# Regrouping the side work of a 27-slot attention loop on one core

### What is the reference?

```python
xn = (x - mu) * rsqrt(var + LN_EPS) * gamma + beta              # x: 32 x 375 x 192
_, idx = top_k(einsum('bnd,d->bn', xn, w) + b[0], int(N * 0.7)) # keep 262 rows
h = take_along_axis(x, idx[..., None], axis=1)

qkv = layernorm(h) @ w_qkv + b_qkv                              # 12 heads of 16
attn = einsum('bhnd,bhmd->bhnm', q * SCALE, k)
attn = softmax(einsum('bhnm,hg->bgnm', attn, w_l) + b_l)
attn = einsum('bhnm,hg->bgnm', attn, w_w) + b_w
h = h + einsum('bhnm,bhmd->bnhd', attn, v) @ w_proj + b_proj

top_w = softmax of the 2 largest of layernorm(h) @ router_w.T   # 8 experts
h = h + sum over e of (silu(xf @ Wg[e].T) * (xf @ Wu[e].T)) @ Wd[e].T * w_e
```

### What was edited?

The order of the side work is changed; the arithmetic is not. The three value products of half a batch go in one slot (20 and 6) instead of in three slots in a row. The eight lifts get slots of their own for the high and the low half; other side work moves by a slot or two, and each pass of the ranking gets its slot. The turned probabilities lag by four slots instead of three, with one more buffer of `prob` and of `wz`. The first norm goes from GpSimd to VectorE. The row numbers of a batch are sent one batch later, in three portions between GpSimd's other work. The prologue is ordered anew: the first batch's scores and scatter go ahead of those of the next two, fills and the head bias are made at other places, and the constants of the routing come after the first lifts.

```diff
-P_RING = 5
-Z_RING = 4
+P_RING = 6
+Z_RING = 5
...
-LAG_T = 3
+LAG_T = 4
...
-        PROJ, N2T, ROUTE, POS = 8, 16, 18, 23
-        HN, HNT, QQ, KK, VV = 0, 1, 3, 5, 10
-        AV = (19, 4)
-        VALUES_OUT = (23, 7)
-        STATS, MEANS, DOTS, WIDE, TURN, RANK = 3, 4, 5, 10, 11, (14, 15, 18)
-        FIRST_HALVES = {1: 1, 2: 5, 3: 8}
+        PROJ, N2T, ROUTE, POS = 9, 17, 19, 24
+        HN, HNT, QQ, KK, VV = 19, 1, 3, 5, 11
+        AV = (20, 6)
+        VALUES_OUT = (23, 8)
+        STATS, MEANS, DOTS, WIDE, TURN, RANK = 3, 4, 5, 11, 13, (14, 15, 16, 17, 18, 18)
...
-        HALF_SLOTS = {(0, 0): 11, (0, 1): 12, (1, 0): 15, (1, 1): 16, (2, 0): 25, (2, 1): 26, (3, 0): RT, (3, 1): RT + 7}
-        assert all(HALF_SLOTS[g, j] >= min(RT, GT * (g + 1)) for g in range(NG) for j in range(2))
-        def halves(b, r, behind, nxt, this, prev):
-            own = [(b, g, j) for (g, j), at in HALF_SLOTS.items() if at + behind == r + RT and this and prev]
-            own += [(b, g, j) for g, at in FIRST_HALVES.items() for j in range(2) if at + behind == r and this and not prev]
-            return own + [(b + 1, g, j) for (g, j), at in HALF_SLOTS.items() if at + behind == r and nxt]
+        HALF_SLOTS = {(0, 0): (7, 9), (0, 1): (9, 11), (1, 0): (20, 21), (1, 1): (20, 22),
+                      (2, 0): (RT + 3, RT + 5), (2, 1): (RT + 3, RT + 7), (3, 0): (RT + 5, RT + 9), (3, 1): (RT + 5, RT + 9)}
+        FIRST_HALVES = {1: (1, 2), 2: (5, 6), 3: (6, 7)}
+        assert all(HALF_SLOTS[g, j][0] >= min(RT, GT * (g + 1)) for g in range(NG) for j in range(2))
+        def halves(b, r, step, nxt, this, prev):
+            own = [(b, g, j) for (g, j), at in HALF_SLOTS.items() if at[step] == r + RT and this and prev]
+            own += [(b, g, j) for g, at in FIRST_HALVES.items() for j in range(2) if at[step] == r and this and not prev]
+            return own + [(b + 1, g, j) for (g, j), at in HALF_SLOTS.items() if at[step] == r and nxt]
         def value_steps(b, r, prev, this):
-            steps = [(bb, p, r - AV[p]) for bb, p, have in ((b, 0, this), (b - 1, 1, prev)) if have]
-            return [(bb, p, s) for bb, p, s in steps if 0 <= s < QUADS]
+            return [(bb, p, s) for bb, p, have in ((b, 0, this), (b - 1, 1, prev)) if have and r == AV[p] for s in range(QUADS)]
...
@@ -574,35 +576,36 @@
...
-            for s in range(AHEAD):
-                sel_score(s)
-            scatter(0)
+            sel_score(0)
             ch.link(pool.memset(qs[:], 0.0))
             ch.link(pool.memset(zsum[:], 1.0))
             ch.link(pool.memset(rz[:], 1.0))
-            ch.link(pool.memset(hres[:], 0.0))
-            ch.link(pool.memset(n2[:], 0.0))
-            ch.link(pool.memset(lg[:], 0.0))
+            scatter(0)
+            pool.sem_inc(prep_ready, 1)
+            for s in range(1, AHEAD):
+                sel_score(s)
             scatter(1)
-            ch.link(pool.memset(ones[:], 1.0))
-            ch.link(pool.affine_select(out=upper[:], in_=ones[0:TILE, 0:TILE], compare_op=ALU.is_gt, fill=0.0,
...
-            pool.sem_inc(prep_ready, 1)
-            scatter(2)
+            def route_consts():
+                ch.link(pool.memset(hres[:], 0.0))
...
+                ch.link(pool.memset(ones[:], 1.0))
...
-            def hn_make(b):
-                wait(pool, hnT_psum, b)
-                wait_apart(pool, x_in_loaded, 32 * b + 32, pool_passed)
-                for t in range(3):
-                    n = SIZES[t]
-                    for to, of in ((slice(0, C), slice(0, C)), (slice(C, DUP), slice(CA, C))):
-                        ins = pool.tensor_scalar(hn[0:n, t, to], x_in[0:n, t, of], x_in[0:n, t, C:C + 1], x_in[0:n, t, C + 1:C + 2],
-                                                 ALU.subtract, ALU.mult)
-                ins.then_inc(hn_ready, 1)
-                pool.wait_ge(hn_ready, b + 1)
...
-            def send_ids(b):
+            def send_ids(b, first, count):
                 wait_apart(pool, slots_ready, b + 1, pool_passed)
-                for t in range(3):
+                for i in range(first, first + count):
+                    t, k = i // 2, i % 2
                     n = SIZES[t]
-                    for k in range(2):
-                        pool.indirect_dma_start(out=who, out_offset=bass.IndirectOffsetOnAxis(ap=slot_u[0:n, k, t:t + 1], axis=0),
-                                                in_=who_out[0:n, k, t, :], in_offset=None).then_inc(ids_sent, 16)
+                    pool.indirect_dma_start(out=who, out_offset=bass.IndirectOffsetOnAxis(ap=slot_u[0:n, k, t:t + 1], axis=0),
+                                            in_=who_out[0:n, k, t, :], in_offset=None).then_inc(ids_sent, 16)
             norm_c = Chain(pool, pool_norm, 7)
             def body(b, odd, prev, this, nxt, nxt2):
+                sent = b >= 2
+                if sent:
+                    send_ids(b - 2, 0, 3)
                 if nxt:
                     pool.wait_ge(qs_ready, b + 2)
                     q_scaled(b + 1, 0)
                     k_again(b + 1, 1 - odd)
                 if b + AHEAD < B:
                     sel_score(b + AHEAD)
+                if sent:
+                    send_ids(b - 2, 3, 2)
                 if nxt:
                     q_scaled(b + 1, 1)
+                if sent:
+                    send_ids(b - 2, 5, 1)
                 if prev:
                     normalize(b - 1)
                 if nxt:
                     q_scaled(b + 1, 2)
                 if this:
                     residual(b)
+                if b + AHEAD < B:
+                    scatter(b + AHEAD)
                 if nxt:
                     q_scaled(b + 1, 3)
-                if nxt2:
-                    hn_make(b + 2)
-                if b + AHEAD < B:
-                    scatter(b + AHEAD)
-                if prev:
-                    if b == 1:
-                        pool.wait_ge(ids_zeroed, 16 * (BLANKS + 2))
-                    send_ids(b - 1)
-            hn_make(0)
+                if b == 1:
+                    pool.wait_ge(ids_zeroed, 16 * (BLANKS + 2))
             pool.wait_ge(w_loaded, 32)
             pool.wait_ge(qs_ready, 1)
             q_scaled(0, 0)
             k_again(0, 0)
             q_scaled(0, 1)
-            hn_make(1)
+            scatter(2)
             for g in range(2, NG):
                 q_scaled(0, g)
+            route_consts()
             later_consts()
             batches_ahead(pool, body)
+            send_ids(B - 1, 0, 6)
...
-            hnT_out(0)
-            q_out(0)
-            k_out(0, 0)
             for row in BL_ROWS:
                 ins = nc.scalar.activation(qh[row:row + 1, 3, :].rearrange("p (r h q) -> p r h q", r=RT, h=H),
                                            blr[row:row + 1, :].unsqueeze(1).unsqueeze(3).to_broadcast([1, RT, H, QT]), ACT.Copy)
             ins.then_inc(bl_hi, 1)
+            hnT_out(0)
+            q_out(0)
+            k_out(0, 0)
             for j in range(2):
                 q_hi(0, 0, j)
...
+                        if b == 1:
+                            pe.wait_ge(consts_ready, 2)
...
-            dve.memset(prob[:], 0.0)
-            dve.memset(qh[CB:CA, 3, :].bitcast(F32), 0.0)
-            ch = Chain(dve, dve_prep, 0)
-            ch.mark(dve.memset(kT[CB:CA, :].bitcast(F32), 0.0))
-            ch.sync()
-            dve.memset(prob[96:128, :, 0:KEEP], 1.0)
-            for parity in range(2):
-                at = (4 * parity + 3) * KEEP
-                for row in BL_ROWS:
-                    ins = dve.memset(kT[row:row + 1, at:at + KEEP].bitcast(F32), 1.0)
-            ins.then_inc(prep_ready, 1)
+            ch.mark(dve.memset(prob[:], 0.0))
...
-                row, own = bank[at][0:NP, 0:N], score[:, s % X_RING, t:t + 1]
-                rank_c.mark(dve.tensor_scalar(junk[:, 0, :], row, own, 0.0, ALU.is_gt, ALU.add, accum_out=above[:, t:t + 1]))
-                rank_c.mark(dve.scalar_tensor_tensor(out=junk[:, 1, :], in0=row, scalar=own, in1=earlier[:, t, :],
-                                                    op0=ALU.is_equal, op1=ALU.mult, accum_out=equal[:, t:t + 1]))
+                rank_c.mark(dve.tensor_scalar(junk[:, 0, :], bank[at][0:NP, 0:N], score[:, s % X_RING, t:t + 1], 0.0, ALU.is_gt, ALU.add,
+                                              accum_out=above[:, t:t + 1]))
+            def count_equal(s, t, at):
+                rank_c.mark(dve.scalar_tensor_tensor(out=junk[:, 1, :], in0=bank[at][0:NP, 0:N], scalar=score[:, s % X_RING, t:t + 1],
+                                                     in1=earlier[:, t, :], op0=ALU.is_equal, op1=ALU.mult, accum_out=equal[:, t:t + 1]))
...
+            def hn_make(b):
+                wait(dve, hnT_psum, b)
+                dve.wait_ge(x_in_loaded, 32 * b + 32)
+                for t in range(3):
+                    n = SIZES[t]
+                    for to, of in ((slice(0, C), slice(0, C)), (slice(C, DUP), slice(CA, C))):
```

(91 more changed lines are left out.)

### What did one profiled run look like?

The page is one execution under the profiler, slowest core; times in us unless marked ns, Lnnn a source line. Parts: engine busy times, 40 slices in busy tenths (PEclk is TensorE's granted clock), DMA queues, the critical chain, the costliest instruction groups (busy, mean ns, idle before and its releaser), DMA issues.

```text
span 2728.8 us, 70483 instructions
## 1 busy us (share of the span) xinstructions
PE 2510.2 (92%) x21633; PEld 2275.8 (83%) x21634; DVE 1566.6 (57%) x5115; ACT 1658.2 (61%) x4906; POOL 1697.2 (62%) x2063
## 2 busy tenths in 40 slices
PE   1799999999999999999999999919999999999998
PEld 1688888888888888888888889818888888888887
DVE  4576777777677777777777775552333333333332
ACT  1677777777787777877777777743333333333333
POOL 5667777777777777777777775434444444444444
PEclk9899999999999999999999999969999999999999
DMA  2111111111111111111111110082222222222222
GB/s 62 34 27 26 30 28 30 32 25 35 26 30 28 31 29 27 34 27 31 27 32 28 24 26 15 19 263 35 38 36 36 36 37 37 35 36 37 37 37 29
DMA packets 124203, 101.73 MB, mean 37 GB/s; under 512 B 48309, under 2 KB 113013, under 8 KB 123826
## 3 DMA queue, kind: packets, MB, share of 16 engines
q0 software_dynamic: 41856, 41.42, 9.2%
q1 hardware_dynamic: 82098, 57.12, 8.6%
HBM read 59.15 MB, written 39.05 MB: 36 GB/s over the span
## 4 chain that ended last, share of the span: by engine, by line
PE 66%; ACT 12%; DVE 9%; issue 6%; POOL 5%; DMA 2%; ACTq 0%; POOLq 0%; SPq 0%; DVEq 0%
PE bank L1146 18%; PE bank L1001 11%; PE bank L1012 10%; PE bank L1162 10%; PE bank L1026 5%; ACT prob L829 4%; PE bank L1036 3%; PE bank L1155 3%; PE bank L979 3%; ACT qh L824 2%; ACT wz L835 2%; DVE parts L1236 2%; POOL n L684 2%; ACT pT L843 2%; DVE qh L1273 2%
## 5 line engine op out<-in xcount | busy, mean ns | idle before, releaser
L1001 PE MATMUL bank<-kT,qh 128*120 128x262 f32 x4320 | 738.5, 301 | 8.0 <-DVE qh L1273 8.0
L1012 PE MATMUL bank<-wz,prob 121*88 121x120 f32 x5184 | 686.4, 268 | 38.4 <-ACT wz L835 33.4
L1012 PEld LDWEIGHTS bank<-wz,prob 121*88 121x88 f32 x5184 | 589.1, 158 | 72.6 <-ACT wz L835 71.4
L1001 PEld LDWEIGHTS bank<-kT,qh 128*120 128x120 f32 x4320 | 573.6, 185 | 42.8 <-issue 42.6
L843 ACT ACTIVATE pT<-bank 88x360 f32<-88x360 f32 (+1 forms) x864 | 400.6, 464 | 322.8 <-PE bank L1012 321.0
L1297 DVE TENSOR_REDUCE nmax<-bank 120x1 f32<-120x262 f32 x864 | 367.3, 425 | 329.0 <-PE bank L1001 320.6
L923 ACT ACTIVATE sg<-bank 128x256 f32<-128x256 f32 x414 | 158.6, 383 | 522.6 <-PE bank L1146 522.6
L1146 PE MATMUL bank<-wgu,x_hi 128*128 x1242 | 465.1, 429 | 1.4 <-DVE x_lo L1519 1.4
L647 POOL TENSOR_TENSOR q_full<-qs,late 128x840 f32<-128x840 f32 (+1 forms) x256 | 401.3, 1589 | 74.6 <-DVE qh L1273 45.6
L829 ACT ACTIVATE prob<-bank,nmax 120x262 f32<-120x262 f32 x864 | 406.4, 470 | 44.4 <-DVE nmax L1297 43.1
L756 POOL DMA_INDIRECT out<-yo,to_row x138 | 220.9, 1601 | 332.6 <-DVE yo L1532 295.3
(11 more groups left out here) (171 smaller groups left out, 3492.4 us busy)
## 6 DMA issues: line engine op xcount, KB each, us to landing
xr<-x SPq DMA_DIRECT2D x32, 281.2 KB
wgu<-WgT SPq DMA_DIRECT2D x8, 768.0 KB, 12.3
wgu<-WuT SPq DMA_DIRECT2D x8, 768.0 KB, 14.5
wd<-WdT SPq DMA_DIRECT2D x1, 4608.0 KB, 29.0
x_in<-xs SPq DMA_DIRECT2D x32, 133.4 KB
x_res<-xs SPq DMA_DIRECT2D x32, 132.0 KB
out<-hres SPq DMA_DIRECT2D x32, 132.0 KB
n_rows<-n SPq DMA_DIRECT2D x32, 132.0 KB
```

The costliest lines, as they stand in the source:

```text
L1001: ins = pe.matmul(score_bank(r)[0:ROWS, 0:KEEP], qh[:, q, ROWS * r:ROWS * r + ROWS], kT[:, (4 * odd + k) * KEEP:(4 * odd + k + 1) * KEEP], ...
L1012: ins = pe.matmul(turned_bank(b, r)[0:TILE, H * n * t:H * n * (t + 1)].rearrange("p (h q) -> p h q", h=H), prob[0:ROWS + 1, (b * RT + r) % ...
```

### What were the times without the change?

| what | value |
|---|---|
| time, median of 3 runs (lowest to highest) | 2725.85 us (2723.56 to 2726.93) |
| the profiled execution: time, span | 2730.56 us, 2728.8 us |
| busy, share of the span: PE, PEld | 92%, 83% |
| busy, share of the span: VectorE, ScalarE, GpSimd | 57%, 61%, 62% |
| PE busy in 0 to 100, 200 to 1500, 1850 to 2728 us | 31.92 of 100, 1237.57 of 1300, 869.84 of 878 us |
| granted TensorE clock over the span | 0.98 |

### Faster or slower?

The kernel now needs 11.7% more time.

The changed kernel takes 3044.63 us (median of 4 runs, 3043.54 to 3045.18) against 2725.1 us: a ratio of 1.1172, 95% interval 1.1152 to 1.1191. The forecast was 2645 us. The profiled execution has a span of 3043.4 us.

What follows compares the result with a forecast made beforehand. No single engine was taken to bound a batch: TensorE paces plain slots, ScalarE's chain those with a lift. 2725.85 less 70 (lifts) and 12 (prologue) gave near 2645 us, range 2595 to 2705 us.

Steps and rivals of the forecast that it cites:

- The moved lifts save 2.2 us a batch, 70 us in all: 32 attention batches: high halves in long TensorE slots recover under half of at most 5.1 us lift delay, 70 us.
- The later row numbers and the norm's move free GpSimd: Attention batches: norm on VectorE and later row numbers free GpSimd, not often on the chain; nothing added.
- The prologue saves 12 us: Prologue: head bias leaves the path (9.5 us), first batch's scatter ahead of other scores saves part; 12 us in all.
- The strongest way to the slower side: Batches: value products delay scores, ScalarE runs dry twice a batch, 1.2 us each; about 2790 us; chance of slower 0.09.

### Why was the prediction wrong?

The main cause of the 319.5 us is that GpSimd's work between a batch's query projection and the second norm of the batch before became longer than TensorE's work for the same slots. GpSimd runs its program in order. That path went from 26.2 to 36.8 us in one batch, while TensorE, in the changed kernel, gets to the norm after 28.3 us; it then stood still for 8.6 us in each batch, and 2.9 us more at the routing step. A lift makes the high half of scaled queries on ScalarE and the low half on VectorE. Moving just the third query group's lifts back to slots 25 and 26 brought 3044.6 us down to 2753.9 us; putting the six transfers of row numbers back as well gave 2725.25 us, the time before.

- **The moved lifts save 2.2 us a batch, 70 us in all: the step that failed.** The prediction priced only where a high half would cost ScalarE less, and put at nothing what the low half does: it gives a buffer of query products back to GpSimd. With two buffers, low halves in slots 5 and 7 of the next batch made GpSimd idle 12 us before its first product; a third buffer alone brought the changed kernel to 2933.6 us, 111 us less, and the rest of what the late lifts cost is left to their slots, where by the traces they stand ahead of the query copy on ScalarE and beside GpSimd's steps on VectorE. The kernel before, given only the late lifts of the third and fourth group, went to 2785.5 us. And the saving did not show either: with a third buffer and the transfers put back, all lifts beside long TensorE slots, the kernel took 2763.8 us, 38 us more than before. By the trace the low halves then stand in slots where VectorE is already held, by 5.29 us in the row statistics, and TensorE waits for VectorE's results instead.
- **The later row numbers and the norm's move free GpSimd, which is seldom on the chain, so nothing is added: this failed too.** GpSimd's busy time did fall, from 1697.2 to 1575.3 us. But three transfers of row numbers, 6.2 us, went from the end of GpSimd's batch, ahead of the first query product, to between that product and the norm; and while a low half held the product's buffer, the room that they left in front was idle time. Putting all six back alone gave 2850.9 us, 194 us less than the changed kernel; that is 6.1 us in 32 batches. That GpSimd was seldom on the chain said little: before, its norm was done 1.1 us before TensorE came for it (860.79 and 861.93). The norm's move was not tried alone.
- **The prologue saves 12 us: right.** The first score products began 10.8 us earlier.
- **The strongest way to the slower side, ScalarE left without scores by the value products in one slot: not what happened.** From 300 to 1500 us ScalarE's waits for the mixing products fell from 227.5 to 120.1 us, and its longest in total, 152.9 us, is for the transpose of the late norm. Its exponential did wait longer, 78.0 us for 24.3, but for VectorE's row maxima, not for scores. The time of 2790 us named for this way was too low by 255 us.

Two delays on one path are not added one by one. The third group's late lifts alone (the changed kernel with the transfers put back) cost 126 us, the moved transfers alone (with those lifts put back) 29 us, both 319 us. With both put back, GpSimd's first query product stands behind all six transfers and starts 5.5 us after the projection (means from 200 to 1500 us). With only the transfers moved it starts after 2.5 us, so half of their 6.2 us comes back; part of the rest falls into waits that GpSimd has with both put back (2.1 us for a low half, 2.4 us for VectorE's moments of the norm), and the norm is 1.1 us later, 28.5 us for 27.4. With late low halves the product starts after 11.0 us either way, nothing comes back, and moving the transfers makes the norm 6.1 us later, 36.8 us for 30.7. Up to TensorE's 27 to 28 us a delay costs nothing; past it, it is TensorE's time.

That TensorE is slower after a wait is the smaller part. Over the same 28 batches, 1488.2 us before and 1808.8 us in the changed kernel, TensorE stood still for 72 and 352 us and was busy for 1416 and 1456 us: 280 of the 320 us are standing still. With both causes put back it was busy for 1388 us, so by that measure the slower products are 68 us. The granted clock was 0.89 from 200 to 1500 us, 0.99 before, and score products took 1.43 us after a wait where 0.85 us is usual. The Trainium skill, "TensorE: Matmul & The Clock Gate", section "HAM oscillation — how this bites in real kernels", describes waits that recur before each piece of work and let each piece start at the low clock; the trace agrees, with those two lengths. No run here held the waits and changed only the clock, so its own share stays open.

The wait at the routing step comes from GpSimd's delay as well. Its last query product of the batch slid onto VectorE's routing, and a sum of 88x24 numbers (ohs L1367) took 1.3 to 3.7 us, where it took 0.18 us before; start, length, engine and line, in the changed kernel:

```profile
814.61 3.72 DVE L1367 TENSOR_TENSOR ohs<-oh 88x24 f32<-88x24 f32 x1
815.48 2.80 POOL L638 TENSOR_TENSOR q_full<-qs,late 128x720 f32<-128x720 f32 x2
```

With both causes put back TensorE's long wait at the routing is gone, but the product meets another VectorE step, 88x3 numbers in 3.35 us where the median was 0.16 us before. VectorE's next row maximum and ScalarE's exponential stand behind that step, and TensorE waits 2.1 us for them in each batch.

What is not settled: the value products in one slot, the first norm on VectorE and the lifts of the first two groups were not tried alone. Together, with lifts of the third group and transfers put back, they are worth nothing: 2725.25 us. That kernel's first score products begin 10.8 us earlier, and its 28 batches take 1499.4 us, 11.2 us more than before, though TensorE is busy for 28 us less. The wait behind the stretched VectorE step, 2.1 us in 32 batches, would be 67 us, an estimate; what the time is without the stretch was not tried. With a third buffer GpSimd's path was still 31.9 us in one batch, 28.5 us with the third group's lifts put back; how these 3.4 us divide between ScalarE's order and VectorE's low halves was read from traces, not tried.

### What carries over to other kernels?

Before a lift, copy or split is moved to a later slot, look up who waits for its buffer, and walk that engine's in-order program from there to the next thing that TensorE takes from it. Compare the length of that walk with TensorE's own time between the same two points; here the slack was 1.1 us, and a first product that starts 5.7 us later and 6.2 us of transfers cost 319 us together, 126 and 29 us alone. Look also at what the work that moves will run beside: a VectorE step of 0.16 us became 3.35 us here. A busy share of 62% that falls to 52% is no gain if what stays is in the wrong order.

### What did the runs show of the hardware?

VectorE and GpSimd held each other up in both directions, more than expected. VectorE steps of tiny size took the length of a GpSimd product that ran beside them: the sum above 3.72 us, where it takes 0.18 us otherwise, and with the third group's lifts and the transfers put back a step on 88x3 numbers, with VectorE's next row maximum behind it:

```profile
858.96 3.36 DVE L1369 TENSOR_SCALAR ed<-ed 88x3 f32<-88x3 f32 x1
859.47 2.81 POOL L638 TENSOR_TENSOR q_full<-qs,late 128x720 f32<-128x720 f32 x2
...
862.75 0.43 DVE L1294 TENSOR_REDUCE nmax<-bank 120x1 f32<-120x262 f32 x1
```

The step and the product both end at 862.3 us. The other way round, with a third buffer alone, GpSimd's score step on 125x3 numbers took 2.73 us in all 20 batches from 300 to 1500 us, beside three low halves on VectorE, where it takes 0.30 us otherwise. With the third group's lifts alone put back, a GpSimd transfer that takes 1.44 us in the changed kernel took 2.79 us beside three low halves:

```profile
844.84 2.64 DVE L1276 TENSOR_TENSOR qh<-q_full,qh 128x720 fp32r<-128x720 f32 x3
846.02 2.79 POOL L685 DMA_INDIRECT who<-who_out,slot_u  x1 [0.31 <-issue]
```

The Trainium skill, "SBUF — State Buffer", section "Who interferes with whom", has VectorE steps with two SBUF inputs, and `tensor_scalar` when its operands meet certain conditions, contend with GpSimd for a shared pair of ports, the later one blocked until the other has finished; the stretched sum and the stretched `tensor_scalar` agree. In both pairs VectorE's record starts 0.5 to 0.9 us before the product's, so by the records it was not the later one; no run here shows when the ports were taken. Not every pair stretched: in the kernel before, a VectorE step with two SBUF inputs (ohs L1365) took 0.18 us inside the first of GpSimd's six steps of the first norm, 820.25 to 821.29 us.

```profile
820.25 4.70 POOL L636 TENSOR_SCALAR hn<-x_in 88x192 f32<-88x192 f32 x6 [0.24 <-POOL q_full L647]
820.39 0.18 DVE L1365 TENSOR_TENSOR ohs<-ohs,valid 88x24 f32<-88x24 f32 x1
```
